# The recurrent layer of a two-layer decoder written anew: mixes on GpSimd, rms weights in the transposes, three quantisations at once

## The edit

The recurrent layer's order is one loop over batches. The mixes of k, v and r are made on GpSimd. The transposes multiply by a diagonal matrix of the rms weight in place of the identity, so VectorE's product with it falls away for k, v and r. The three maps of a batch share one maximum, one set of scale factors, one rounding and three banks of PSUM; mean squares come from one ScalarE square and twelve one-column matmuls. k and v come out in channel layout directly: the scale of a token is spread over the partitions by a matmul and multiplied in by VectorE; r's scale goes into the tanh. The power is GpSimd's, the other small steps VectorE's. Both products of exponentials with v are GpSimd's. The weights' quantisation stands ahead of the feed-forward layer, and the cross keys in its second batch. Some DMA semaphores are shared to make room (`sent` and `landed` give the semaphore and its count); the feed-forward layer's buffers lie elsewhere. Cut to its core, engine by engine:

The schedule:

```diff
-                for kind, lag in (("mix", 0), ("wkv", 1), ("lin", 3), ("quant", 2), ("rms", 0), ("wkv", 2),
-                                  ("scale", 1), ("sums", 0), ("turned", 3), ("ln_b", 5)):
-                    if kind == "wkv":
-                        if chain:
-                            yield (f"wkv{2 * (s % 4 - 1) + lag}", 0, b, 0)
-                    elif 0 <= s - lag < len(slots) and slots[s - lag]:
-                        if kind != "ln_b" or slots[s - lag][2] == 3:
-                            yield (kind, *slots[s - lag])
-                if s >= 14 and s % 4 == 2 and (s - 14) // 4 < NB - 1:
...
+            yield ("mix", 0)
+            yield ("square", 0)
+            yield ("mix", 1)
+            yield ("ffn_ln", NB - 1)
+            for b in range(-1, NB + 2):
+                for kind, c in (("most", b + 1), ("wkv1", b), ("out", b - 2), ("small", b + 1), ("scale", b + 1),
+                                ("mix", b + 2), ("wkv2", b), ("gate", b - 1), ("wkv3", b), ("round", b + 1),
+                                ("wkv4", b), ("var_o", b - 1), ("wkv5", b), ("small_o", b - 1), ("scale_o", b - 1),
+                                ("lin", b + 1), ("round_o", b - 1), ("square", b + 2), ("ln_b", b - 2),
+                                ("project", b - 2)):
+                    if 0 <= c < (NB - 1 if kind == "project" else NB) and (kind, c) not in (("mix", 1), ("square", 0)):
+                        yield (kind, c)
```

TensorE:

```diff
+                elif kind == "square":
+                    m = mixed[:, b % 2]
+                    if b == 0:
+                        pe.wait_ge(S["r_diag"], 1)
+                    for w in range(3):
+                        out = take(w, ("r_q", 3 * b + w + 1))
                         pe.wait_ge(S["r_mix"], 3 * b + w + 1)
+                        for t in range(TB):
+                            last = mm(out[:, t * P:(t + 1) * P], m[:, w, t * P:(t + 1) * P], diag[:, w, :])
+                        last.then_inc(S["r_zt"], 1)
+                    pe.wait_ge(S["r_sq"], b + 1)
+                    out = take(5, ("r_var", b + 1))
+                    for w in range(3):
+                        for t in range(TB):
+                            at = TB * w + t
+                            last = mm(out[:, at:at + 1], squares[:, w, t * P:(t + 1) * P], ones[:, 0:1])
+                    last.then_inc(S["r_ssm"], 1)
+                elif kind == "round":
+                    pe.wait_ge(S["r_xq"], b + 1)
+                    for ws, bank in (((0, 1), 3), ((2,), 4)):
+                        out = take(bank, ("r_xf", 2 * b + bank - 2)).bitcast(BF16)
+                        for w in ws:
+                            for t in range(TB):
+                                at = (w % 2) * SEQ + t * P
+                                last = nc.tensor.transpose(out[:, at:at + P], x_q[:, w, t * P:(t + 1) * P],
+                                                           ident_b[:, :])
+                        last.then_inc(S["r_xt"], 1)
+                elif kind == "lin":
+                    k = tok[:, b % 2]
+                    if b == 0:
+                        pe.wait_ge(S["r_wq"], 4)
+                    pe.wait_ge(S["r_xf"], 2 * b + 1)
+                    for w in range(2):
+                        out = take(w, ("r_sc", b + 1))
+                        for t in range(TB):
+                            last = mm(out[:, t * P:(t + 1) * P], k[:, 4, w, t:t + 1].to_broadcast([P, P]), ident)
+                    last.then_inc(S["r_sb"], 1)
+                    for w, bank in ((0, 2), (1, 5)):
+                        mm(take(bank, ("r_kf", 2 * b + w + 1)), w_q[:, w, :], x_qf[:, w, :]).then_inc(S["r_lin"], 1)
+                    pe.wait_ge(S["r_xf"], 2 * b + 2)
+                    out = take(6, ("r_tanh", b + 1))
                     for t in range(TB):
+                        last = mm(out[:, t * P:(t + 1) * P], x_qf[:, 2, t * P:(t + 1) * P], w_q[:, 2, :])
+                    last.then_inc(S["r_lin"], 1)
+                elif kind == "gate":
+                    pe.wait_ge(S["r_w"], b + 1)
+                    turn(take(7, ("z_gate", b + 1)), wkv.rearrange("p (t c) -> p t c", t=TB)).then_inc(S["z_t"], 1)
+                elif kind == "round_o":
+                    pe.wait_ge(S["z_xq"], b + 1)
+                    out = take(7, ("z_xf", b + 1)).bitcast(BF16)
+                    for t in range(TB):
+                        last = nc.tensor.transpose(out[:, t * P:(t + 1) * P], x_q3[:, 0, t * P:(t + 1) * P],
                                                    ident_b[:, :])
+                    last.then_inc(S["z_xt"], 1)
+                elif kind == "out":
+                    pe.wait_ge(S["z_xf"], b + 1)
+                    out = take(6, ("ln_mv", 3 * NB + b + 1))
                     for t in range(TB):
+                        last = mm(out[:, t * P:(t + 1) * P], x_q3[:, 1, t * P:(t + 1) * P], w_q[:, 3, :])
+                    last.then_inc(S["z_mm"], 1)
```

ScalarE:

```diff
+                elif kind == "square":
+                    act.wait_ge(S["r_mix"], 3 * b + 3)
+                    if b:
+                        act.wait_ge(S["r_ssm"], b)
+                    nc.scalar.activation(squares[:, :, :], mixed[:, b % 2], ACT.Square).then_inc(S["r_sq"], 1)
+                elif kind == "scale":
+                    k = tok[:, b % 2]
+                    act.wait_ge(S["r_r2"], b + 1)
+                    if b:
+                        act.wait_ge(S["r_xq"], b)
+                        act.wait_ge(S["r_kf"], 2 * b)
+                    for w in range(3):
+                        for t in range(TB):
+                            last = nc.scalar.activation(shifted_q[:, w, t * P:(t + 1) * P],
+                                                        ps[:, w, t * P:(t + 1) * P], ACT.Identity,
+                                                        scale=k[:, 5, w, t:t + 1], bias=consts[:, 2:3])
+                        last.then_inc(S["r_q"], 1)
+                elif kind == "round":
+                    act.wait_ge(S["r_xt"], 2 * b + 1)
+                    if b:
+                        act.wait_ge(S["r_lin"], 3 * b)
+                    nc.scalar.copy(x_qf[:, 0:2, :].rearrange("p w q -> p (w q)"), ps[:, 3, :].bitcast(BF16))\
+                        .then_inc(S["r_xf"], 1)
+                    act.wait_ge(S["r_xt"], 2 * b + 2)
+                    nc.scalar.copy(x_qf[:, 2, :], ps[:, 4, :].bitcast(BF16)[:, 0:SEQ]).then_inc(S["r_xf"], 1)
+                elif kind == "lin":
+                    k = tok[:, b % 2]
+                    act.wait_ge(S["r_sb"], b + 1)
+                    nc.scalar.copy(shifted_q[:, 0:2, :], ps[:, 0:2, :]).then_inc(S["r_sc"], 1)
+                    act.wait_ge(S["r_lin"], 3 * b + 3)
+                    if b >= 2:
+                        act.wait_ge(S["z_gate"], b - 1)
                     for t in range(TB):
+                        last = nc.scalar.activation(gate[:, b % 2, t * P:(t + 1) * P], ps[:, 6, t * P:(t + 1) * P],
+                                                    ACT.Tanh, scale=k[:, 4, 2, t:t + 1])
+                    last.then_inc(S["r_tanh"], 1)
```

VectorE:

```diff
+            dve.wait_ge(S["r_sum"], 1)
+            after(ts(w_mean[:, :], ps[:, 6, 0:4], 1.0 / (P * P), 1e-5, ALU.mult, ALU.max))
+            ts(w_half[:, 0:2], w_mean[:, 0:2], 1.0, None, ALU.mult)
+            ts(w_half[:, 2:3], w_mean[:, 2:3], 0.5, None, ALU.mult)
+            after(nc.vector.reciprocal(w_inv[:, :], w_mean[:, :]))
+            for w in range(4):
+                t = arg[:, 0, w * P:(w + 1) * P]
+                after(ts(t, mat("r" + "kvro"[w]), w_inv[:, w:w + 1], MAGIC, ALU.mult, ALU.add))
+                after(ts(t, t, MAGIC, 1.0, ALU.subtract, ALU.min))
+                ts(w_q[:, w, :], t, -1.0, None, ALU.max).then_inc(S["r_wq"], 1)
+            for w in range(3):
+                last = ts(diag[:, w, :], mat("ident"), col("rms_" + "kvr"[w]), None, ALU.mult)
+            last.then_inc(S["r_diag"], 1)
+            ts(mix_c[:, :], cols[:, 2:5], -1.0, 1.0, ALU.mult, ALU.add).then_inc(S["r_diag"], 1)
+            nc.vector.memset(state[:, :, 0:1], 0.0)
...
+                if b == 1:
+                    rotated(KEYS)
+                    dve.wait_ge(S["r_eps"], 1)
+                    after(ts(log_w[:, 1:2], log_w[:, 0:1], -1.0, None, ALU.mult))
...
-                        if n >= 2:
-                            dve.wait_ge(S["r_zt"], n - 1)
-                        ts(m[:, 0:1], x_f[:, b, 0:1], 0.0, None, ALU.mult)
-                        after(ts(m[:, 1:SEQ], x_f[:, b, 0:SEQ - 1], mix_c[:, w:w + 1], None, ALU.mult))
-                        stt(m, x_f[:, b, :], cols[:, 2 + w:3 + w], m, ALU.mult, ALU.add).then_inc(S["r_mix"], 1)
...
-                    if w < 3:
-                        tt(as_tiles(weighed[:, u, :]), tiles(n % 2), rms, ALU.mult).then_inc(S["r_u"], 1)
...
+                if kind == "most":
+                    dve.wait_ge(S["r_zt"], 3 * (b + 1))
+                    if b >= 2:
```

(140 more changed lines are left out.)

280 lines of the change are left out of this document (75 added, 205 removed).

## What the kernel has to compute

```python
def act_quant(x):
    scale = 127.0 / jnp.clip(jnp.max(jnp.abs(x), axis=-1, keepdims=True), 1e-05, None)
    return jnp.clip(jnp.round(x * scale), -128, 127) / scale
def bit_linear(x, w, rms_w):
    xn = rms_norm(x, rms_w)          # x * rsqrt(mean(x * x) + 1e-8) * rms_w
    return act_quant(xn) @ weight_quant(w).T      # weights rounded to -1, 0, 1 times a mean
shifted = jnp.pad(hidden, ((0, 0), (1, 0), (0, 0)))[:, :-1]
k_in = hidden * time_mix_key + shifted * (1 - time_mix_key)       # v_in, r_in alike
k = bit_linear(k_in, w_key, rms_key)
v = bit_linear(v_in, w_value, rms_value)
r = jax.nn.sigmoid(bit_linear(r_in, w_receptance, rms_receptance))
rwkv = wkv_with_eps(time_decay, time_first, k, v)   # a scan over the tokens, per channel:
#   out = (e1 * alpha + e2 * v) / (e1 * beta + e2), with a running maximum eps in e1 and e2
return bit_linear(r * rwkv, w_output, rms_output)
```

## The kernel as it stood

| | before |
|---|---|
| median of 3 runs | 930.96 us (926.72 to 932.15) |
| profiled execution | 926.87 us, span 925.1 us |
| busy in the span | PE 586.7 us (63%), DVE 570.2 (62%), ACT 436.9 (47%), POOL 220.8 (24%) |
| granted TensorE clock, mean | 0.782 |
| 420 to 440 us | DVE busy 13.51 us of 20, ACT 8.42, POOL 7.23, clock 1.00 |
| 480 to 500 us | DVE 19.28, ACT 8.48, POOL 6.68, clock 0.50 |
| 540 to 560 us | DVE 16.71, ACT 11.30, POOL 6.75, clock 0.50 |
| 600 to 620 us | DVE 10.65, ACT 6.77, POOL 1.63, clock 0.50 |

### Profiler output for the unedited kernel

The page is one execution under the profiler, slowest core; times in us unless marked ns, Lnnn a source line. Parts: engine busy times, 40 slices in busy tenths (PEclk is TensorE's granted clock), DMA queues, the critical chain, the costliest instruction groups (busy, mean ns, idle before and its releaser), DMA issues.

```text
span 925.1 us, 10525 instructions
## 1 busy us (share of the span) xinstructions
PE 586.7 (63%) x3604; PEld 303.9 (33%) x3604; DVE 570.2 (62%) x1201; ACT 436.9 (47%) x792; POOL 220.8 (24%) x317
## 2 busy tenths in 40 slices
PE   3689888788666987686233133325564763569993
PEld 1112122122214665445122132113232331546651
DVE  1688778789346773236788979756343446924643
ACT  1037677767764665443164363422432641125653
POOL 4303040101033441054333323211000001720222
PEclk8569999999976998889555555555877995759996
DMA  3621321212012200000030000202102000000000
GB/s 108 244 98 20 52 46 33 38 22 27 2 17 29 24 2 1 1 0 1 10 11 1 0 1 10 24 0 37 27 13 35 3 0 0 1 1 1 1 23 23
DMA packets 23845, 22.87 MB, mean 25 GB/s; under 512 B 7520, under 2 KB 23016, under 8 KB 23536
## 3 DMA queue, kind: packets, MB, share of 16 engines
q1 hardware_dynamic: 22592, 21.21, 12.2%
q10 hardware_dynamic: 1200, 0.98, 0.4%
HBM read 7.21 MB, written 1.05 MB: 9 GB/s over the span
## 4 chain that ended last, share of the span: by engine, by line
PE 37%; DVE 31%; ACT 14%; issue 8%; POOL 5%; ACTq 2%; DMA 2%; SPq 0%; DVEq 0%; POOLq 0%
PE ps L582 28%; DVE max_t L1258 6%; PE ps L589 5%; ACT x_t L921 3%; PE ps L706 3%; ACT arena L1002 3%; ACTq L457 2%; DVE ln_st L1202 2%; DVE arena L1501 1%; DVE x_mx L1239 1%; DMA q_st<-max_p 1%; POOL arena L1631 1%; DVE arena L1353 1%; DVE arena L1518 1%; DVE arena L1232 1%
## 5 line engine op out<-in xcount | busy, mean ns | idle before, releaser
L1258 DVE TENSOR_REDUCE max_t<-ps 128x1 f32<-128x512 f32 x256 | 159.5, 683 | 45.9 <-PE ps L582 44.4
L582 PE MATMUL ps<-arena,q_st 48*128 48x512 bf16 (+1 forms) x512 | 114.2, 339 | 62.0 <-issue 21.9
L1002 ACT ACTIVATE arena<-ps 128x1024 f32<-128x1024 f32 x128 | 124.7, 1024 | 44.1 <-PE ps L582 43.5
L582 PE MATMUL ps<-arena,v_aug 128*32 128x512 f32 (+1 forms) x768 | 109.8, 645 | 14.8 <-ACT o_f L1064 10.3
L582 PE MATMUL ps<-q_st,arena 51*128 51x512 bf16 (+1 forms) x320 | 98.5, 411 | 12.5 <-ACT arena L1002 8.1
L582 PEld LDWEIGHTS ps<-arena,q_st 48*128 48x128 bf16 (+1 forms) x512 | 36.6, 110 | 156.2 <-DVE max_t L1258 82.0
L582 PE MATMUL ps<-mats,arena 128*128 128x128 f32 x544 | 77.4, 297 | 14.2 <-POOL arena L1719 12.4
L1622 POOL TENSOR_TENSOR ln_rs<-ln_mv,consts 128x4 f32<-128x4 f32 x32 | 7.5, 233 | 296.4 <-DVE ln_mv L1205 296.4
L582 PEld LDWEIGHTS ps<-mats,arena 128*128 128x128 f32 x544 | 70.0, 206 | 24.6 <-DVE arena L1312 12.6
L589 PE MATMUL ps<-mats,x_t 128*128 128x128 f32 x80 | 18.4, 371 | 69.3 <-ACT x_t L921 69.3
L1058 ACT ACTIVATE arena<-ps 77x1024 f32<-77x1024 f32 x32 | 32.4, 1019 | 50.4 <-PE ps L582 50.4
(11 more groups left out here) (212 smaller groups left out, 1110.9 us busy)
## 6 DMA issues: line engine op xcount, KB each, us to landing
q_st<-parts SPq DMA_DIRECT2D x48, 128.0 KB
mats<-in_mats SPq DMA_DIRECT2D x1, 2688.0 KB, 14.0
q_st<-parts SPq DMA_DIRECT2D x36, 64.0 KB
arena<-parts SPq DMA_DIRECT2D x36, 64.0 KB
x_t<-in_x_t SPq DMA_DIRECT2D x1, 1024.0 KB
out_x<-x_t SPq DMA_DIRECT2D x16, 64.0 KB, 1.6
rows<-in_rows SPq DMA_DIRECT2D x1, 960.0 KB
x_f<-in_x_f SPq DMA_DIRECT2D x1, 768.0 KB, 5.9
```

The source lines that it names most:

```text
L582: return nc.tensor.matmul(out, lhs, rhs, start=start, stop=stop, **k)
L1002: nc.scalar.activation(e_buf[:, r % 4, j:j + 2, :], ps[:, j:j + 2, :], ACT.Exp, scale=SCALE)\
L1258: nc.vector.tensor_reduce(max_t[:, u % 2, t, at:at + 1], ps[:, banks[0], :], AX_X, ALU.max, negate=True).then_inc(S["a_max"], 1)
```

## Expected

VectorE was taken to bound the recurrent layer: 131 us after the first scan instead of 144 (13 less), 4 from an earlier start, 2 lost in feed-forward, about 15 less, 17 with overlap; 914 us, range 893 to 936.

## Timing with the edit

The edit cost 5.2% of the run time.

| | after |
|---|---|
| median of 4 runs | 979.64 us (977.68 to 984.05) |
| kernel before, on the same chip | 931.56 us; ratio 1.0525, interval 1.0463 to 1.0588: slower |
| profiled execution | span 976.8 us |
| busy in the span | PE 615.5 us, DVE 541.0, ACT 430.6, POOL 265.4 |
| 460 to 480 us | DVE busy 1.93 us of 20, ACT 3.59, POOL 19.52, clock 0.50 |

The account below looks back on a forecast made before the run.

Parts of the forecast that it names:

- first scan at 472 to 475 us: Recurrent layer's opening: two sets of mixes, a layer norm and a 3.5 us clearing precede the first power; hardly earlier than 477.4.
- the 2 us that it allowed there: Feed-forward part: weight quantisation and cross keys moved ahead of or into it, where VectorE has room, may cost 2 us.
- the first two batches, which have mixes beside them: Recurrent layer: the mix stands in POOL's order between the two exponential products the division needs; 26 and 33 us estimated.
- the last two batches and the drain: End of the recurrent layer: batches without a mix at 28 and 26 us, then 18 us to drain.
- 34 us less work: VectorE in the recurrent layer: mixes, rms products and several token operations removed; about 25 us a batch instead of 34.
- The price of a mix on GpSimd: Mixes of k, v and r moved to POOL: three mixes cost an estimated 8 to 11 us.
- a one-input pass: Part of a mix on POOL: one input over 512 elements, taken as 0.61 us.
- the 2.04 us that the prediction took: Two-input pass of a mix on POOL: priced from a two-input product beside a busy VectorE.
- its strongest danger: VectorE holds POOL off: contended sets of mixes take 15 us or more, stalling two batches' wkv and the opening; 938 us.

## Review

### Why the prediction was wrong

The prediction was 914 us, range 893 to 936; the kernel took 979.64, 48 us more than the kernel before. The main cause is the mixes on GpSimd: with them alone back on VectorE the kernel took 944.99 us, 34.6 less. The rest is the projection of the next layer's queries set right behind the norm's transposes (12.3 us less with that moved one batch later) and the cross keys inside the feed-forward layer (6.0 less with them behind it, hardly clear of the spread of the runs). With all three put back the time was 929.63 us, ratio 0.9991 to the kernel before, interval 0.9959 to 1.0023.

The stretches of the recurrent layer, in us, from the traces. The prediction's first entry is its first scan at 472 to 475 us less 442.7, which is the old end of the feed-forward layer and the 2 us that it allowed there. A batch runs from its first scan to that of the next; the drain is what lies behind, up to the layer's last statistics:

| stretch | predicted | the change | mixes on VectorE | projection later | all three back |
|---|---|---|---|---|---|
| end of the feed-forward layer to the first scan | 29 to 32 | 48.4 | 32.9 | 48.4 | 37.4 (with the keys in it) |
| the first two batches, which have mixes beside them | 59 | 79.1 | 62.0 | 79.1 | 61.9 |
| the last two batches and the drain | 72 | 96.7 | 96.9 | 81.1 | 81.7 |

With the mixes on VectorE the first two stretches take about what was predicted, and the third does not move; with the projection later it is the other way round.

**VectorE's saving was sized nearly right.** The prediction counted 34 us less work; over the span VectorE was busy for 570.2 us before and 541.0 after, 29 less. But less work on the engine that bounds a stretch is a gain only while nothing new makes it wait, and its idle time in the recurrent layer rose from 37 to 117 us.

**The price of a mix on GpSimd was the step that failed.** The prediction took 0.61 us for a one-input pass from a cast of 512 elements, and 8 to 11 us for the three mixes of a batch. The trace after, with VectorE idle for most of the time, shows 1.60, 1.57 and 1.27 us for the three passes of a mix, and 14.4 and 14.0 us for the first two sets (445.4 to 459.8 and on to 473.8 us). A two-input pass cost less than the 2.04 us that the prediction took; the two one-input passes cost more by far. The 0.61 us belonged to another operation, a conversion to bf16 with no scalar per partition; the two differ by a factor of 2.6. The Trainium skill (GPSIMD Engine Reference, Engine selection) says that one-input operations on this engine are "roughly line-rate" and two-input ones about twice as slow as on VectorE; here the one-input passes took longer than the two-input sum, 1.57 against 1.27 us, and the shift product took 1.60 us where VectorE's had taken 0.48, so the measurement decides.

**Contention was real and smaller than the price itself.** Beside a busy VectorE the set for the third batch took 17.0 us (505.4 to 522.4). GpSimd's timeline there (start us, us, engine, line, operation; L1787 and L1790 are the one-input passes, L1791 the sum, L1807 the product that the division's sum waits for):

```profile
505.38 0.22 POOL L1786 TENSOR_SCALAR arena<-x_f 128x1 f32<-128x1 f32 x1
505.57 2.16 POOL L1787 TENSOR_SCALAR arena<-x_f,mix_c 128x511 f32<-128x511 f32 x1
507.71 3.57 POOL L1790 TENSOR_SCALAR mix_x<-x_f,cols 128x512 f32<-128x512 f32 x1
511.37 1.73 POOL L1791 TENSOR_TENSOR arena<-mix_x,arena 128x512 f32<-128x512 f32 x1
...
521.16 1.26 POOL L1791 TENSOR_TENSOR arena<-mix_x,arena 128x512 f32<-128x512 f32 x1
522.38 1.27 POOL L1807 TENSOR_TENSOR arena<-arena,q_st 128x512 f32<-128x512 f32 x1
```

The same pass took 3.57 us at 507.7, while VectorE ran two scans, a rounding and a product, and 1.57 once VectorE had stopped at 512.0. The Trainium skill (GPSIMD Engine Reference, Specifications) states that GpSimd's SBUF interfaces are shared with VectorE and that some VectorE instructions contend for them; the trace agrees. The prediction named contention as its strongest danger, sets of 15 us or more and 938 us in all. It was right about the engine and about the length of a set; but 14.0 of the 17.0 us are there without contention, and 938 us is still 42 short.

**Where GpSimd's time went on the path.** Two sets of mixes (28.4 us, where 16 to 22 were allowed), a norm and a clearing stood ahead of the first power, so the first scan started at 500.4 us, where the prediction had 472 to 475. With the mixes on VectorE the way from the end of the feed-forward layer to the first scan fell from 48.4 to 32.9 us; most of the rest of the delay is the feed-forward layer's. Later the sum ahead of the division waited 11.8 and 8.8 us for the product that GpSimd issued behind the mixes (1.27 us at 522.38, above). With the mixes set behind that product instead, this wait all but went and the transposes waited longer in its place; the first two batches took 71.2 us instead of 79.1, and the kernel 6.2 us less. With the mixes on VectorE the two batches took 62.0. So order is the smaller part and the length of the mixes the larger.

**The drain was missed.** For the two batches without mixes and the drain the prediction had 28, 26 and 18 us, 72 together; from 579.5 to 676.2 us the trace has 96.7, and 96.9 with the mixes on VectorE, so the mixes have no part in it. The prediction has no term for the projection of the next layer's queries and did not follow where its input comes from. The timeline after, 604 to 613 us, shows it:

```profile
604.09 0.42 DVE L1569 TENSOR_SCALAR x_q<-weighed 128x512 bf16<-128x512 f32 x1
604.57 0.61 PE L892 MATMUL ps<-ident_b,x_q 128*128 128x128 bf16 x4 [4.42 <-DVE x_q L1569]
605.21 0.59 ACT L1201 COPY x_q<-ps 128x512 bf16<-128x512 bf16 x1 [1.38 <-PE ps L892]
605.69 1.65 ACT L963 ACTIVATE x_t<-ln_in,ln_rs 128x128 f32<-128x128 f32 x4
607.39 1.12 PE L598 MATMUL ps<-mats,x_t 128*128 128x128 f32 x4 [2.22 <-ACT x_t L963]
608.55 0.59 ACT L971 COPY x_f<-ps 128x512 f32<-128x512 f32 x1 [1.21 <-PE ps L598]
609.18 3.78 PE L591 MATMUL ps<-x_f,mats 128*128 128x512 f32 x4 [0.67 <-ACT x_f L971]
...
613.00 1.41 DVE L1394 SCALAR_TENSOR_TENSOR d_t<-ps,cols,rope_q 128x512 f32<-128x512 f32 x2 [8.49 <-PE ps L591]
```

Seven links one behind the other, and VectorE idle for 8.4 to 8.5 us three times. The statistics of the norm applied here (L963) had ended at 584.4 us: it is ScalarE's order, which puts the norm behind the copy of the next batch's rounded values, that makes one chain of the seven. Before, the norm's transposes lay several slots ahead of the projection and the wait was 0.8 us in all. Moving the projection a batch later won 12.3 of these 25 us, since a wait of 10.9 us for the output map came up, most of it in the drain. No run moved the norm alone.

**The feed-forward layer.** The prediction allowed 2 us for the keys there. The layer's last statistics came 11.3 us later than before. ScalarE's part of the keys waits for VectorE's, which stands behind VectorE's last steps for the first batch, and so the third batch's Relu and GpSimd's squares came late (a wait of 13.3 us, 4.0 with the keys behind the layer). From the last statistics ahead of the layer to its own last ones lie 45.4 us before, 56.7 after and 45.6 with the keys behind the layer, so this delay is the keys'. From there to the first scan it took 50.4 us with them behind, against 48.4, so in the traces 9 us are won; the medians differ by 6.0. The profiled execution of that run had reached the layer 6.8 us later, in code that is the same, and four runs that spread over 8 us do not settle which of the two figures holds.

**And the part that was meant to pay?** With the three placements undone, the diagonal transposes, the common quantisation and the batch order spend 15 us less VectorE time over the span than the kernel before and end in the same time. VectorE's longest waits then are for ScalarE's copy of the spread scales (12.7 us), the output map (10.9) and the transposes of the next batch (8.1), where the longest before were 10.9, 6.2 and 4.6. Wider steps, each done once for three maps, seem to leave VectorE less other work to fill its waits with. That these waits are what keeps the saving from showing is read from the trace; no run removed them, and the cause stays open.

### What to carry to other kernels

Price a move to another engine by a row of the same operation, operands and length on that engine; a row of another operation, however near it looked, was off by a factor of 2.6 here. When work leaves the bounding engine, follow the new engine's program order to the next thing that the old one needs from it: 17 us of mixing in front of a 1.3 us product made VectorE wait for 11.8 us, and then for 8.8. And keep a consumer several steps behind the norm or transpose that feeds it, in every engine's order; set right behind, the whole chain of small steps was paid, 8.5 us each time.

### What the runs showed of the hardware that had not been expected

On GpSimd a pass of 512 elements with a scalar per partition took 1.57 us with nothing beside it, against 1.27 us for a sum of two tensors of that size and 0.61 us for a cast to bf16. A pass of one element per partition took 0.22 us. The power took 1.02 us for 4 columns and 2.23 us for 12 beside an idle VectorE.

The two engines hold each other up both ways. In the kernel before, a VectorE step of 0.23 us took 3.54 us (442.71 to 446.25) while GpSimd cleared 4096 columns (442.67 to 446.17). With the mixes back on VectorE one shift product of 0.48 us took 3.01 us beside the same clearing:

```profile
456.71 3.50 POOL L1685 MEMSET q_st<- 128x4096 f32 x1
457.49 3.01 DVE L1497 TENSOR_SCALAR arena<-x_f,mix_c 128x511 f32<-128x511 f32 x1
```

With all three placements undone the clearing fell beside other VectorE steps and stretched none of them.
